# Two graph layers and an attention block on one core: first-layer biases off the TensorE queue, a transposed adjacency as input, and a new order of the work

## The chip, the cores and the metric

One core of one Trainium2 chip. The metric is the device time of one execution in microseconds (us), median over runs.

## The reference

128 graphs of 128 nodes with 384 features each (D = 384). For every graph:

```python
h = relu(layernorm(x))                       # eps 1e-5
for l in (0, 1):                             # two layers of digcn
    u = h @ h.T / sqrt(384)
    a = softmax(u) * adj
    attn = a / (a.sum(-1) + 1e-10)
    ctx = (attn*upper) @ (h@Wl.T + bl) + diag(attn)*(h@Ws.T + bs) + (attn*lower) @ (h@Wr.T + br)
    h = relu((ctx - ctx.mean()) / sqrt(ctx.var() + 1e-12) * ln_w[l] + ln_b[l])
x = x + h
h = relu(layernorm(x))
q, k, v = h@Wq.T, h@Wk.T, h@Wv.T + bv        # 12 heads of 32
a = q @ k.T * 384**-0.5 + adj                # rows that are all zero are masked
x = x + (softmax(a) @ v) @ Wo.T + bo
```

The biases of the digcn layers (`bl`, `bs`, `br`) are not zero.

## The kernel before

The graphs go through a software pipeline written out by hand. One step of it works on six graphs at once: `t` enters, `g1` to `g5` are those that entered one to five steps earlier. Every engine has its own list of calls in its `step` function and runs it in that order, step after step (133 steps, the middle ones in a loop of two steps a turn); semaphores join the lists. So the order of work is the order of the lines in five `step` functions, for TensorE (PE), VectorE (DVE), ScalarE (ACT), GpSimd (POOL) and the DMA queue of SyncE (SP). The eight PSUM banks are shared by hand as well: each PE call first waits for the last reader of its bank.

Float32 values are split into two float16 halves (hi and lo), and a product is three matmuls, `three` (L1130 to L1132): hi·hi, hi·lo, lo·hi. ACT makes the high half (`h_hi_of`, L555; `qk_hi`, L619; `probs_hi`, L627), DVE or POOL the low one (`h_lo_of`, L759; `qk_lo`, L879; POOL `probs_lo`, L494), and a transposing DMA on SP turns both for PE (`turn_h`, `turn_probs`, `turn_o`). `h_lo_of(0, t)` ends the normalisation of the input; `h_turned[0]` says that its halves have landed.

A digcn layer `l` of a graph is on PE: `graph_scores` (9 matmuls of 128 columns), `value_biases` (L1147), three `node_values` (LEFT, SELF, RIGHT; 9 matmuls of 384 columns each) that add onto the biases in PSUM, and `weigh_values` (L1171, two float32 products of four passes). The centred biases are three rows at partitions 0, 32 and 64, with their low halves in the rows below, and a matmul of 32 rows by a constant puts each into its bank:

```python
for w in range(3):
    rows = slice(32 * w, 32 * (w + 1))
    pe.matmul(val_ps[l][w][:, 0:D], bias_one[rows, :], bias_hi[rows, l, :], start=True, stop=False)
```

ACT copies the values to SBUF (`side_values`, L611, for LEFT and RIGHT; `self_copy`, L602). The weights of the edges come from the exponentials (`graph_exp`, ACT), masked by `side_adj`, which DVE makes once per graph (`adj_sides`, L775) from the adjacency that PE has transposed (`transpose_adj`, L1160). POOL multiplies the adjacency by the identity for its diagonal (`diagonal_adj`, L481), and `soft_diagonal` (DVE, L795) reduces it with the exponentials. After `weigh_values` DVE forms the row's total (`total`, L808), its square times a small constant (`total_squared`, L814), the context (`digcn_ctx`, L824), and, with ACT's sum of squares (`squares_of`, L575), the variance (`digcn_var`, L854); POOL raises it to the power -1/2 (`rstd_of`, L466); `digcn_scale` (L860) and `shift` (L834) normalise.

In step `t` PE does layer-0 `graph_scores` of `t`, the rest of layer 0 and all of layer 1's values of `g1`, `graph_scores` of layer 1 and its weighting of `g2`, Q, K, V (`project_qk`, `project_v`) and the head scores (L1197) of `g3`, and the weighting by probabilities and the output projection of `g5`. DVE adds the adjacency to the head scores (`head_scores`, L898, four groups of three heads), adds V's bias (`v_biased`, L886) and writes the output (`output`, L847); POOL makes `x1_bo` (L487).

## Time and profile before

| | |
|---|---|
| median of 3 runs | 2794.02 us (2791.47 to 2796.77) |
| profiled execution | 2791.28 us |
| its span, first to last instruction | 2789.6 us |
| mean granted TensorE clock | 0.99 |
| PE busy | 2667.2 us, 96% |
| DVE busy | 2348.0 us, 84% |
| ACT busy | 2083.4 us, 75% |
| POOL busy | 1151.8 us, 41% |
| DMA queue of SP | 49.6% of 16 engines |

Busy time counts a moment once, even where two instructions of an engine overlap, as matmuls, DVE and ACT instructions do here: an entry's length is longer than what it adds to its queue, and the distance from one start to the next tells the latter. Weights, scales and biases are prepared in the first 70 us.

### The profile page before, as it was taken

The numbers are of one execution on the slowest core, as the hardware profiler recorded it, in microseconds if no ns is written. First come the engines' busy times: TensorE is split into PE (matmuls) and PEld (weight loads), VectorE is DVE, ScalarE is ACT, GpSimd is POOL, SyncE is SP. The second block draws the span as 40 slices with busy tenths as digits, with TensorE's granted clock in tenths as the row PEclk, the third lists the DMA queues.
The fourth block names the chain that finished last, engine by engine and source line by source line (L and its number), as shares of the span: only waits on it lengthen the run. The fifth ranks groups of instructions, "written<-read, shape, count | busy, mean of one in ns | idle before, by whom it ended". The sixth has DMA issues, their size and how long they took to land.

```text
span 2789.6 us, 96458 instructions
## 1 busy us (share of the span) xinstructions
PE 2667.2 (96%) x29696; PEld 1830.8 (66%) x29696; DVE 2348.0 (84%) x10196; ACT 2083.4 (75%) x7819; POOL 1151.8 (41%) x1555
## 2 busy tenths in 40 slices
PE   0899999999999999999999999999999999999994
PEld 0466666666666666666666667666666666666663
DVE  7588888888888888888888888888888888888884
ACT  1377787777777777777777778777777777787774
POOL 0144444444444444444444444444444444444442
PEclk9999999999999999999999999999999999999996
DMA  3256445545455455454555544544555545545544
GB/s 109 44 105 118 107 108 117 108 110 111 108 115 109 108 117 110 109 113 108 114 108 108 117 108 108 117 108 110 111 108 114 109 108 117 110 108 115 108 107 73
DMA packets 917091, 301.35 MB, mean 108 GB/s; under 512 B 830518, under 2 KB 917052, under 8 KB 917052
## 3 DMA queue, kind: packets, MB, share of 16 engines
q1 hardware_dynamic: 916332, 300.87, 49.6%
q8 instruction: 18, 0.29, 0.0%
q14 instruction: 21, 0.17, 0.0%
q10 hardware_dynamic: 720, 0.01, 0.0%
HBM read 74.21 MB, written 25.17 MB: 36 GB/s over the span
## 4 chain that ended last, share of the span: by engine, by line
PE 93%; DVE 3%; DMA 1%; issue 1%; SPq 1%; POOL 0%; ACT 0%; DVEq 0%; POOLq 0%; ACTq 0%
PE bank L1130 26%; PE bank L1131 25%; PE bank L1132 25%; PE bank L1171 12%; PE bank L1197 3%; PE bank L1147 2%; PE bank L1160 1%; PE bank L1164 0%; DMA pT<-prob_hl 0%; DMA hT<-h_split 0%; DVE bounds L713 0%; SPq L372 0%; DVE wd_raw L1046 0%; DVE wd_lo L723 0%; DVE w_sum L1044 0%
## 5 line engine op out<-in xcount | busy, mean ns | idle before, releaser
L1130 PE MATMUL bank<-wd_hi,hT 128*128 128x384 f16 x2304 | 755.0, 328 | 3.9 <-DMA hT<-h_split 3.9
L1131 PE MATMUL bank<-wd_lo,hT 128*128 128x384 f16 x2304 | 753.7, 327 | 0.0
L1132 PE MATMUL bank<-wd_hi,hT 128*128 128x384 f16 x2304 | 753.4, 327 | 0.0
L494 POOL TENSOR_TENSOR prob_hl<-prob,prob_hl 128x384 f16<-128x384 f32 x512 | 500.9, 979 | 242.9 <-ACT prob_hl L627 235.1
L584 ACT ACTIVATE prob<-score_neg,shifted_top 128x128 f32<-128x128 f32 x1536 | 499.1, 392 | 5.2 <-DVE shifted_top L838 5.2
L466 POOL TENSOR_TENSOR rstd<-var,half_neg 128x1 f32<-128x1 f32 x512 | 283.1, 553 | 497.2 <-DVE var L739 271.8
L594 ACT ACTIVATE score_junk<-score_neg 128x128 f32<-128x128 f32 x1536 | 452.5, 301 | 0.0
L898 DVE CUSTOM_DVE_ANT_0 score_neg<-bank,adj_s,scl 128x128 f32<-128x128 f32 x1536 | 438.5, 347 | 1.4 <-issue 1.3
L555 ACT ACTIVATE h_split<-h_nat 128x384 f16<-128x384 f32 x384 | 198.3, 516 | 296.0 <-DVE h_nat L747 292.6
L1130 PE MATMUL bank<-hT,wm_hi 128*128 128x128 f16 x2304 | 394.1, 220 | 2.5 <-DMA hT<-h_split 2.5
L1132 PE MATMUL bank<-hT,wm_lo 128*128 128x128 f16 x2304 | 394.2, 220 | 0.0
L1131 PE MATMUL bank<-hT,wm_hi 128*128 128x128 f16 x2304 | 394.2, 220 | 0.0
L611 ACT ACTIVATE val<-bank 128x384 f32<-128x384 f32 x512 | 248.4, 485 | 170.9 <-PE bank L1132 170.8
L481 POOL TENSOR_TENSOR adj_diag<-adj_in,ident 128x128 f32<-128x128 f32 x128 | 84.8, 663 | 673.7 <-DVE row L795 673.7
L1171 PE MATMUL bank<-val,sides 128*128 128x386 f32 x1024 | 355.5, 490 | 1.3 <-DVE o_nat L936 1.3
L759 DVE SCALAR_TENSOR_TENSOR h_split<-h_nat,h_split 128x384 f16<-128x384 f32 x384 | 213.7, 556 | 156.6 <-ACT h_split L555 156.6
L1132 PEld LDWEIGHTS bank<-wd_hi,hT 128*128 128x128 f16 x2304 | 225.8, 98 | 150.4 <-issue 1.9
L1130 PEld LDWEIGHTS bank<-wd_hi,hT 128*128 128x128 f16 x2304 | 225.2, 98 | 143.7 <-DMA hT<-h_split 4.7
L1131 PEld LDWEIGHTS bank<-wd_lo,hT 128*128 128x128 f16 x2304 | 225.6, 98 | 125.5 <-issue 1.5
L594 ACT ACTIVATION_READ_ACCUMULATOR score_junk<-score_neg 128x1 f32 x1536 | 296.9, 193 | 0.0
L627 ACT ACTIVATE prob_hl<-prob 128x384 f16<-128x384 f32 x512 | 265.6, 519 | 4.1
L1171 PEld LDWEIGHTS bank<-val,sides 128*128 128x128 f32 x1024 | 185.5, 191 | 107.6 <-DVE o_nat L936 1.5
(156 smaller groups left out, 7013.5 us busy)
## 6 DMA issues: line engine op xcount, KB each, us to landing
x_in<-in_x SPq DMA_DIRECT2D x128, 192.0 KB, 2.7
x_res<-in_x SPq DMA_DIRECT2D x128, 192.0 KB, 2.4
out<-out_sb SPq DMA_DIRECT2D x128, 192.0 KB, 1.9
adj_in<-in_adj SPq DMA_DIRECT2D x128, 64.0 KB, 2.2
adj_late<-in_adj SPq DMA_DIRECT2D x128, 64.0 KB, 2.0
pT<-prob_hl SPq DMA_TRANSPOSE x512, 2.8
hT<-h_split SPq DMA_TRANSPOSE x384, 2.7
wd_raw<-in_w_digcn SPq DMA_DIRECT2D x6, 576.0 KB, 8.4
```

Of the source, the lines that this page charges most:

```text
L466: pool.tensor_tensor(rstd[s][:, :], var2[s][:, :], half_neg[:, :], ALU.pow).then_inc(rstd_made[s], 1)
L494: pool.tensor_tensor(prob_hl[:, r, 1], prob[:, r], prob_hl[:, r, 0], ALU.subtract).then_inc(prob_lo_made[r], 1)
L584: ins = act.activation(prob[:, r, c, :], score_neg[:, r, c, :], ACT.Exp, bias=shifted_top[:, r, c:c + 1], scale=-1.0)
L594: ins = act.activation(score_junk[:, r, c, :], score_neg[:, r, c, :], ACT.Copy, accum_out=score_sum[:, r, c:c + 1])
L611: act.activation(val[l][:, side, 0:D], val_ps[l][w][:, 0:D], ACT.Copy, scale=VAL_SCALE).then_inc(val_made[l][side], 1)
L627: act.activation(prob_hl[:, r, 0], prob[:, r], ACT.Copy).then_inc(prob_hi_made[r], 1)
L759: dve.scalar_tensor_tensor(h_split[s][:, 1, :], h_nat[s][:, :], 0.0, h_split[s][:, 0, :], ALU.max, ALU.subtract).then_inc(hT_lo_made[s], 1)
L898: ins = dve.tensor_tensor_reduce(score_neg[:, r, c, :], s_ps[r][:, c * 128:(c + 1) * 128], adj_s[:, :], s_scale_neg, HIGHEST, ALU.add, ALU ...
L1130: pe.matmul(out_ap, a_hi, b_hi, start=first, stop=False)
L1131: pe.matmul(out_ap, a_hi, b_lo, start=False, stop=False)
L1132: return pe.matmul(out_ap, a_lo, b_hi, start=False, stop=last)
L1171: ins = pe.matmul(ctx_ps[l][:, 0:D + 2], sides[l][:, side, :], val[l][:, side, :], start=side == 0, stop=side == 1)
```

## The change

1. The first layer's biases no longer go through PE. They are broadcast over the partitions (`bias0_b`, three rows of 384) and centred and scaled in the prologue. DVE's new `side_values` replaces ACT's copy for layer 0 and adds them for LEFT and RIGHT; ACT copies SELF to `self_raw`, and POOL's new `self_bias` adds the bias. Layer 1 keeps its matmuls and ACT's copies.
2. The adjacency comes transposed and with its diagonal as a 129th column from the host (`adj_turned`). `transpose_adj` is gone, `adj_sides` reads the loaded tile, and `diagonal_adj` copies one column by a product with ones; `soft_diagonal` takes the identity and that column as a scalar.
3. `total` writes into column 384 of the context tile, column 385 holds a small constant, and ACT's sum of squares runs over 386 columns. `total_squared` and `digcn_var` are gone; POOL raises the sum of squares itself, and the factor sqrt(384) is in the LayerNorm weights.
4. All five `step` lists and the table of PSUM banks are new. All of layer 0 now lies in step `t`, V moves from `g3` to `g4`, and DVE's `head_scores` 0, 1 and 2 from `g3` to `g4`.

The core of the diff:

```diff
-        u_ps = [banks[4][:, 0:128], banks[3][:, 0:128]]
-        adjT_ps, expT_ps = banks[6][:, 0:128], banks[0][:, 0:128]
-        val_ps = [(banks[5], banks[4], banks[2]), (banks[3], banks[5], banks[6])]
-        ctx_ps = [banks[3], banks[2]]
-        q_ps, k_ps, v_ps = banks[1], banks[0], banks[4]
+        u_ps = [banks[0][:, 0:128], banks[5][:, 0:128]]
+        expT_ps = banks[3][:, 0:128]
+        val_ps = [(banks[2], banks[7], banks[5]), (banks[1], banks[2], banks[6])]
+        ctx_ps = [banks[5], banks[1]]
+        q_ps, k_ps, v_ps = banks[7], banks[4], banks[5]
...
+            def self_bias(l, g):
+
+                pool.wait_ge(self_copied[l], g.done())
+                if g.back(1).begun():
+                    pool.wait_ge(ctx_made[l], g.back(1).done())
+                pool.tensor_tensor(self_val[l][:, :], self_raw[:, :], bias0_b[:, SELF, :], ALU.add).then_inc(self_made, 1)
...
-                pool.tensor_tensor(adj_diag[:, g.parity, :], adj_in[:, g.parity, :], ident[:, :], ALU.mult).then_inc(adj_diag_made, 1)
+                pool.tensor_tensor(adj_diag[:, g.parity, :], adj_in[:, g.parity, 128:129], one_col[:, :],
+                                   ALU.mult).then_inc(adj_diag_made, 1)
...
-                dve.tensor_tensor(side_adj[:, g.parity, :, :], adjT_ps.unsqueeze(1).broadcast_to([128, 2, 128]),
+                dve.tensor_tensor(side_adj[:, g.parity, :, :], adj_in[:, g.parity, 0:128].unsqueeze(1).broadcast_to([128, 2, 128]),
                                   side_mask[:, :, :], ALU.mult).then_inc(side_adj_made, 1)
...
-                dve.tensor_scalar(weighted_sum[l][:, 1:2], ctx_ps[l][:, D:D + 1], weighted_sum[l][:, 0:1], eps_l[l], ALU.add,
+                if g.back(1).begun():
+                    dve.wait_ge(squares_made[l], g.back(1).done())
+                dve.tensor_scalar(ctx_sb[l][:, D:D + 1], ctx_ps[l][:, D:D + 1], weighted_sum[l][:, 0:1], eps_l[l], ALU.add,
                                   ALU.mult).then_inc(total_step[l][1], 1)
...
+            def side_values(l, side, g):
+
+                w = (LEFT, RIGHT)[side]
+                dve.wait_ge(val_done[l][w], g.done())
+                if g.back(1).begun():
+                    dve.wait_ge(ctx_done[l], g.back(1).done())
+                dve.scalar_tensor_tensor(val[l][:, side, 0:D], val_ps[l][w][:, 0:D], VAL_SCALE, bias0_b[:, w, :], ALU.mult,
+                                         ALU.add).then_inc(val_made[l][side], 1)
...
-            def digcn_var(l, g):
-
-                dve.wait_ge(squares_made[l], g.done())
-                dve.wait_ge(total_step[l][2], g.done())
-                dve.tensor_scalar(var2[1 + l][:, :], squares[l][:, :], 1.0 / D, weighted_sum[l][:, 2:3],
-                                  ALU.mult, ALU.add).then_inc(ctx_var_made[l], 1)
...
+            dve.tensor_scalar(lnw[:, 1, :], lnw[:, 1, :], D ** 0.5, None, ALU.mult)
...
+            own(dve.tensor_reduce(b_sum[:, 1:4], bias0_b[:, :, :], X_AXIS, ALU.add))
...
+            own(dve.tensor_tensor(bias0_b[:, :, :], bias0_b[:, :, :],
+                                  b_mean_neg[:, 1:4].unsqueeze(2).broadcast_to([128, 3, D]), ALU.add))
+            dve.tensor_scalar(bias0_b[:, :, :], bias0_b[:, :, :], val_scale[0], None, ALU.mult)
...
-                                wd_lo[:, l, w, c, :], False, c == C - 1)
+                                wd_lo[:, l, w, c, :], l == 0 and c == 0, c == C - 1)
...
-            def transpose_adj(g):
-                pe.wait_ge(adj_loaded[g.parity], g.loads())
-                pe.transpose(adjT_ps, adj_in[:, g.parity, :], ident[:, :]).then_inc(adjT_done, 1)
```

The new lists show best as instructions. First place, PE from the K projection to the head scores, before (`hT2` is the normalised input of the attention, `hT0` that of layer 0; where "..." stands the same group of matmuls goes on):

```order
L1130 MATMUL bank0<-hT2,wm_hi 128x128 [waits h_turned2,sides_made1]
...
L1130 MATMUL bank4<-hT0 128x128 [waits h_turned0,self_copied0]
...
L1160 MATMUL bank6<-ident,adj_in 128x128 [waits adj_loaded0,val_made11]
L1130 MATMUL bank5<-wm_hi,oT 128x384 [waits o_turned,val_made00]
...
L1130 MATMUL bank4<-wm_hi,hT2 128x384 [waits exp_done0]
...
L1147 MATMUL bank3<-bias_hi,bias_one 128x384 [waits out_made,side_adj_made,total_step0_1]
L1147 MATMUL bank5<-bias_hi,bias_one 128x384
L1147 MATMUL bank6<-bias_hi,bias_one 128x384
L1197 MATMUL bank0<-k_hi,q_hi 128x128 [waits score_made3,q_lo_made,ctx_made1,k_lo_made]
```

and with the change:

```order
L1142 MATMUL bank4<-hT2,wm_hi 128x128 [waits h_turned2,out_made]
...
L1179 MATMUL bank5<-val0,sides0 128x386 [waits val_made00,sides_made0,val_made01]
L1179 MATMUL bank5<-val0,sides0 128x386 [waits val_made01]
L1159 MATMUL bank1<-bias_hi,bias_one 128x384 [waits val_made00,o_step2,total_step1_1]
L1159 MATMUL bank2<-bias_hi,bias_one 128x384
L1159 MATMUL bank6<-bias_hi,bias_one 128x384
L1205 MATMUL bank7<-k_hi,q_hi 128x128 [waits sides_made1,q_lo_made,exp_done0,k_lo_made]
```

Layer-0 scores, the transpose, the output projection and V stood between K and the head scores; now it is layer 0's weighting, and the trio ahead of the scores stays.

Second place, DVE from layer 0's context to the input's low half, before:

```order
L824 SCALAR_TENSOR_TENSOR ctx_sb0<-self_val0,row0,bank3 128x384 [waits ctx_done0,squares_made0,self_copied0,diag_made0]
L801 TENSOR_SCALAR weighted_sum1<-row1 128x1 [waits diag_made1]
L808 TENSOR_SCALAR weighted_sum0<-bank3,weighted_sum0,scl 128x1 [waits ctx_done0,total_step0_0]
...
L886 SCALAR_TENSOR_TENSOR v_sb<-bank4,bv_b 128x384 [waits v_lo_made,v_done]
L729 BN_STATS stats0<-x_in 128x6 [waits x_loaded0]
...
L747 TENSOR_SCALAR h_nat0<-x_in,mean_var0,rstd0 128x384 [waits hT_lo_made0,rstd_made0]
...
L759 SCALAR_TENSOR_TENSOR h_split0<-h_nat0,h_split0 128x384 [waits h_turned0,hT_hi_made0]
```

and with the change (the `L298 MEMSET` opens a group of head scores):

```order
L890 SCALAR_TENSOR_TENSOR k_lo<-bank4,k_hi 128x384 [waits k_hi_made]
L823 TENSOR_SCALAR ctx_sb0<-bank5,weighted_sum0,scl 128x1 [waits squares_made0,ctx_done0,total_step0_0]
L842 SCALAR_TENSOR_TENSOR ctx_sb0<-self_val0,row0,bank5 128x384 [waits ctx_done0,squares_made0,self_made,diag_made0]
L742 BN_STATS stats0<-x_in 128x6 [waits x_loaded0]
L298 MEMSET carrier 1x1 [waits prob_made0,score_summed0,adj_scaled,s_done0]
...
L760 TENSOR_SCALAR h_nat0<-x_in,mean_var0,rstd0 128x384 [waits hT_lo_made0,rstd_made0]
...
L772 SCALAR_TENSOR_TENSOR h_split0<-h_nat0,h_split0 128x384 [waits h_turned0,hT_hi_made0]
```

Layer 0's total and context now stand directly ahead of the next graph's input, which PE takes up in the same step; before, PE took it up one step later.

## Rows read from the trace of the kernel before

**Rows 1.** Busy time by stretch: us, each engine busy (x instructions), clock, DMA.
```profile
2200.00:2600.00 400.00, 400.00 (x4457) 274.80 (x4456) 346.18 (x1539) 310.15 (x1171) 173.80 (x233) 1.00 0.51 112
```

**Rows 2.** Waits of TensorE, whole program: us in total, times, longest us.
```profile
PE bank L1130 <- DMA hT<-h_split: 78.5, 7, 70.3
```

**Rows 3.** Chain that ended last, in order of time: start us, us, what.
```profile
967.29 2.60 PE bank L1171 x8
988.00 2.60 PE bank L1171 x8
...
2520.29 2.60 PE bank L1171 x8
```

**Rows 4.** Timeline of TensorE, one step: start us, us, engine, line, operation.
```profile
1408.09 0.28 PE L1160 MATMUL bank<-ident,adj_in 128*128 128x128 f32 x1
1408.20 0.33 PE L1130 MATMUL bank<-wm_hi,oT 128*128 128x384 f16 x1
...
1416.23 0.33 PE L1132 MATMUL bank<-wd_hi,hT 128*128 128x384 f16 x1
1416.49 0.34 PE L1147 MATMUL bank<-bias_hi,bias_one 32*128 32x384 f16 x3
1416.76 0.23 PE L1130 MATMUL bank<-hT 128*128 128x128 f16 x1
```

**Rows 5.** The same timeline: weighting, Q and K, head scores, end of output projection.
```profile
1401.97 2.76 PE L1171 MATMUL bank<-val,sides 128*128 128x386 f32 x8
1404.57 0.22 PE L1130 MATMUL bank<-hT,wm_hi 128*128 128x128 f16 x1
...
1407.53 0.22 PE L1132 MATMUL bank<-hT,wm_lo 128*128 128x128 f16 x1
...
1409.67 0.33 PE L1130 MATMUL bank<-wm_hi,hT 128*128 128x384 f16 x1
...
1411.24 0.23 PE L1197 MATMUL bank<-k_hi,q_hi 32*128 32x128 f16 x1
```

**Rows 6.** Groups by line, 600 to 2600 us: busy us, mean ns, idle before.
```profile
L759 DVE SCALAR_TENSOR_TENSOR h_split<-h_nat,h_split 128x384 f16<-128x384 f32 x290 | 161.4, 556 | 118.4 <-ACT h_split L555 118.4
...
L886 DVE SCALAR_TENSOR_TENSOR v_sb<-bank,bv_b 128x384 f32<-128x384 f32 x97 | 53.6, 553 | 0.0
...
L854 DVE TENSOR_SCALAR var<-squares,weighted_sum 128x1 f32<-128x1 f32 x192 | 41.1, 214 | 28.4 <-ACT square_junk L575 16.6
...
L814 DVE TENSOR_SCALAR weighted_sum<-weighted_sum 128x1 f32<-128x1 f32 x192 | 40.5, 211 | 0.0
...
L611 ACT ACTIVATE val<-bank 128x384 f32<-128x384 f32 x386 | 187.3, 485 | 113.5 <-PE bank L1132 113.4
...
L487 POOL TENSOR_TENSOR x_bo<-x,bo_b 128x384 f32<-128x384 f32 x97 | 96.3, 993 | 0.0
...
L481 POOL TENSOR_TENSOR adj_diag<-adj_in,ident 128x128 f32<-128x128 f32 x96 | 64.5, 672 | 509.6 <-DVE row L795 509.6
```

**Rows 7.** Timeline of VectorE in the same step.
```profile
1409.97 0.62 DVE L847 SCALAR_TENSOR_TENSOR out_sb<-bank,scl,x_bo 128x384 f32<-128x384 f32 x1 [0.67 <-PE bank L1132]
...
1412.10 0.35 DVE L898 CUSTOM_DVE_ANT_0 score_neg<-bank,adj_s,scl 128x128 f32<-128x128 f32 x1
...
1414.56 0.55 DVE L886 SCALAR_TENSOR_TENSOR v_sb<-bank,bv_b 128x384 f32<-128x384 f32 x1
...
1419.23 0.55 DVE L759 SCALAR_TENSOR_TENSOR h_split<-h_nat,h_split 128x384 f16<-128x384 f32 x1
```

**Rows 8.** DMA issues: KB each, median us from issue to landing.
```profile
hT<-h_split SPq DMA_TRANSPOSE x384, 2.7
```

**Rows 9.** Chain that ended last, prologue.
```profile
59.77 0.97 DVE bias_rows L1114
```

**Rows 10.** One line each, 600 to 2600 us: duration ns min/median/max.
```profile
L759 DVE SCALAR_TENSOR_TENSOR h_split<-h_nat,h_split x290: 547/558/598, 600.2 to 2599.3; 128x384 f16<-128x384 f32 x145
...
L494 POOL TENSOR_TENSOR prob_hl<-prob,prob_hl x388: 902/915/1208, 601.1 to 2595.0; 128x384 f16<-128x384 f32 x194
```

More of the change, by code:

```diff
@@ L248, in two_gnn_blocks @@
         diag_made = [sem(f"diag_made{l}") for l in range(L)]
-        total_step = [[sem(f"total_step{l}_{k}") for k in range(3)] for l in range(L)]
+        total_step = [[sem(f"total_step{l}_{k}") for k in range(2)] for l in range(L)]
         sides_made = [sem(f"sides_made{l}") for l in range(L)]
@@ L252, in two_gnn_blocks @@
         ctx_made = [sem(f"ctx_made{l}") for l in range(L)]
-        ctx_var_made = [sem(f"ctx_var_made{l}") for l in range(L)]
         ctx_scaled = [sem(f"ctx_scaled{l}") for l in range(L)]
@@ L452, in _ @@
             pool.memset(half_neg[:, :], -0.5).then_inc(consts_made, 1)
+            pool.memset(one_col[:, :], 1.0).then_inc(consts_made, 1)
+            for l in range(L):
+                pool.memset(ctx_sb[l][:, :], ROOT_TINY).then_inc(consts_made, 1)
             pool.memset(least[:, :], SMALLEST).then_inc(consts_made, 1)
@@ L600, in self_copy @@
                 if g.back(1).begun():
-                    act.wait_ge(ctx_made[l], g.back(1).done())
-                act.activation(self_val[l][:, :], val_ps[l][SELF][:, 0:D], ACT.Copy,
+                    act.wait_ge(self_made if l == 0 else ctx_made[1], g.back(1).done())
+                act.activation((self_raw if l == 0 else self_val[1])[:, :], val_ps[l][SELF][:, 0:D], ACT.Copy,
                                scale=VAL_SCALE).then_inc(self_copied[l], 1)
@@ L1024, in step @@
+                if g4.exists():
                     top_not_zero(g4)
+                if g5.exists():
+                    output(g5)
+                if g2.exists():
+                    digcn_scale(1, g2)
                 if t.exists():
-                    adj_sides(t)
+                    attn_sides(0, t)
+                    rest_of_total(0, t)
+                if g2.exists():
+                    shift(1, g2)
                 if g3.exists():
                     qk_lo(0, g3)
-                if g5.exists():
-                    output(g5)
@@ L1146, in value_biases @@
                     rows = slice(32 * w, 32 * (w + 1))
-                    pe.matmul(val_ps[l][w][:, 0:D], bias_one[rows, :], bias_hi[rows, l, :], start=True, stop=False)
+                    pe.matmul(val_ps[l][w][:, 0:D], bias_one[rows, :], bias_hi[rows, :], start=True, stop=False)
             def node_values(l, w, g):
```

488 lines of the change are left out of this document (229 added, 259 removed).

## The prediction

> **What bounds the kernel now.** I read the busy times by stretch first, then TensorE's waits, then its own timeline, and only then the other engines. In the steady part PE is busy for all of 400 us, VectorE (DVE) for 346.2, ScalarE (ACT) for 310.2 and GpSimd (POOL) for 173.8 [rows 1]. The reader is to see two things there: PE has no idle time at all, and DVE is not far behind it. PE's waits say the same from the other side: its largest sum, 78.5 us in 7 waits, holds one of 70.3 us, which is the prologue [rows 2]. In the chain of waits the same eight matmuls come back every step: 967.29 and 988.00 are neighbours, 20.71 us apart, and from 988.00 to 2520.29 there are 74 steps, so **a step takes 20.706 us** [rows 3]. In a kernel whose PE never waits, a step can become shorter only by what leaves PE's queue, and it does so only as long as nobody else becomes late.
>
> **What leaves PE.** (1) The three bias matmuls of the first layer. They use 32 rows of the array each and run side by side: a trio shows as one entry of 0.34 us. But what the queue pays is read from the starts around it: the last full matmul starts at 1416.23, the trio at 1416.49, the next matmul at 1416.76. That is 0.53 us between two full matmuls, and without the trio it would be one matmul's 0.163 (nine such take 1.47 us, 1408.20 to 1409.67) [rows 4, 5]. So the trio costs 0.53 - 0.16 = 0.37 us. (2) The transpose of the adjacency starts at 1408.09 and the next matmul at 1408.20: 0.11 us [rows 4]. Both go, once per graph: 128 x 0.48 = **61.2 us**. The step would be 20.706 - 0.478 = 20.23 us. The layer-1 trio stays, and still stands directly ahead of the head scores. What stands ahead of it is now a four-pass float32 product and no longer a float16 one; I take that switch at nothing, between 0 and the 0.1 us by which the trio of the trace starts late (1416.49 against 1416.39) [rows 4], and not below, since nothing there becomes shorter.
>
> **What comes to the others, per step.** DVE gets two scalar_tensor_tensor from PSUM with an SBUF operand, 128x384; the nearest row is v_sb (bank and bv_b) with 553 ns, so +1.11. It loses the two squared totals (211 ns) and the two variance sums (214 ns), -0.85 [rows 6]. Its work goes from 346.2/400 x 20.706 = 17.92 to 18.18 us, 90% of the shorter step: still 2.0 us short of PE. The adjacency sides now read SBUF in place of PSUM: taken as equal. ACT loses two PSUM copies of 485 ns [rows 6]: 16.05 to 15.08 us. POOL gets one 128x384 addition (x_bo: 993 ns) and its 128x128 product (672 ns) becomes one of 128x1, which costs something between nothing and the 672 it had [rows 6]: 9.0 to between 9.3 and 10.0 us. By sums alone PE stays the bound. On the DMA queue the adjacency load grows from 128 to 129 columns and keeps its place far ahead of its reader: nothing.
>
> **Where the new order is tight.** Three hand-overs had microseconds of cover and now have little.
>
> *Q and K.* Now the last K matmul starts at 1407.53 and the head scores at 1411.24, 3.7 us later, with the output and V projections between [rows 5]. After the change only the weighting of layer 0 (half of the 2.60 us from 1401.97 to 1404.57, so 1.30) and the trio's late start (0.10; the scores run beside the trio) stand there: 1.40 us of cover. What must fit in: PE to the reader, at most the 0.30 seen from 1409.67 to 1409.97 [rows 5, 7], ACT's copy 0.485, DVE's k_lo 0.553 [rows 6], and two semaphores, 0.05 each by my estimate: 1.34 to 1.44. Between nothing lost and 0.1 us per step (ACT or DVE a little late); I take 0.05, 6.4 us in all. Nothing can be gained there.
>
> *The first layer's round.* Today a graph's layer 0 reads transposed inputs made long before. In the new order DVE handles the next graph's input only after this graph's ctx, so there is a ring of one step: PE from the first SELF matmul to the end of the weighting (four groups of nine at 1.47, nine narrow ones of scores 0.50, Q and K from 1404.57 to 1407.53 and one more matmul 3.02, and 1.30) = 10.70 [rows 4, 5]; PE to DVE 0.30; DVE from the total to h_lo; the transposing DMA; PE again. For DVE I take the stretch of the trace with nearly the same instructions: v_sb starts at 1414.56, the input's h_split at 1419.23 and ends at 1419.78, 5.22 us. Out go v_sb (0.52 by my estimate from its 0.55), one normalisation, one shift of tops and one small sum (together 0.5), in come the total and ctx (0.8), one group of head scores (three took 2.46, so 0.82) and one small scaling (0.15): 6.0 us [rows 7]. The DMA takes 2.7 us, with 0.2 around it [rows 8]. Ring: 10.70 + 0.30 + 6.0 + 2.9 = **19.9 us** against a step of 20.23. It holds with 0.3 us to spare. The number rests on starts, not on the entries' lengths, which overlap: with three entries of 0.35 for a group of scores the two groups alone would add 0.5 us and break the ring's margin.
>
> *V and the rest of DVE.* After h_lo DVE goes on without a pause until PE's layer-0 results arrive; 2.0 us of idle time per step must be enough for all waits. I take no loss for it and keep it for the range.
>
> **Ends of the program.** The prologue prepares the first layer's biases on 1152 broadcast columns; today's 768-column step took 0.97 us [rows 9]. Three such steps now handle 1152 + 384, and the second LayerNorm weight is scaled: about +2 us. In the fill, layer 0 comes a step earlier, and in the drain V and the head scores a step later. One whole layer-0 block is 4.4 + 0.5 + 1.3 = 6.2 us of PE: 0, between -6 and +6.
>
> **Sum.** 2789.6 - 61.2 + 6.4 + 2 = 2736.8 us of span. The profiled execution took 2791.28, 1.7 above its span: 2738.5. The median of the three runs, 2794.02, lies 2.7 above that execution, so on its scale **2741 us**, a ratio of 0.981.
>
> **The rivals.**
> (A) *PE still the bound, DVE too late at one or two places.* The ring has 0.3 us, K's hand-over none; 2.0 us idle on DVE have to cover waits for ACT (two h_split), PE (three places) and POOL (two rstd). For it: today DVE stands 118.4 us of 2000 at h_split waiting for ACT alone [rows 6], and PE does not care; with shorter leads it would. A loss of 0.15 to 0.35 us per step more gives 2760 to 2786. Against: all of that is within the 2.0.
> (B) *The ring passes today's step, and the kernel is slower.* One mechanism, at one place: PE waits for hT of the next graph. It decides from 20.71 us on, 0.8 above my sum: 0.5 if the scores cost their entries' lengths, and as much again if ACT's h_split or POOL's rstd is late inside DVE's part. At 20.9 it is 128 x 0.2 = 26 us slower than before, near 2820. Against it: three groups of scores really do pass in 2.46 us [rows 7].
> (C) *POOL holds DVE up.* 290 h_split instructions, with two SBUF operands each, took 547 to 598 ns although POOL worked 43% of that time, while POOL's own prob_hl went from 902 up to 1208 ns [rows 6, 10]: if someone yields, it is POOL, and at most 0.3 us. Should POOL's new 0.99 us addition stop DVE for its whole length once per step, DVE would have 19.2 us of work in 20.2; the ring, if it is struck there, would be 20.9: near 2820 as well. The Trainium skill (SBUF — State Buffer, "Who interferes with whom") states such a lock: a DVE instruction with two SBUF inputs and a GpSimd instruction that reads SBUF share an interface, and the second to start blocks until the first ends. By that rule the addition could hold DVE for its length; the trace shows no DVE instruction of h_split held for more than 0.05 us.
> (D) *Nothing comes of it*: the trio's cost returns as the wait at K's hand-over, 0.4 us or more per step; it needs ACT or DVE to be 0.4 late exactly there: 2788 to 2800.
> That the change does not do what it says is excluded by the order of instructions: both are gone from PE's queue.
>
> **Chances.** Forecast (2726 to 2760) 0.68; A 0.20; D within 0.2% 0.03; B 0.06; C 0.03. Without the 6.4 of K's hand-over and with the 6 of the fill it is 2729, and below 2726 I see nothing more to gain. The forecast and most of A are held by **2726 to 2775**; what lies above is 0.2 or a bit less. A difference of 0.2% (5.6 us) is what a measurement of this kernel can tell from none; so faster 0.88, same 0.03, slower 0.09.
>
> **What would show it.** Right: steps of 20.23 to 20.33 us between neighbouring weightings in the chain; PE waits in the steady part under 0.1 us per step, and those at the head scores for k_lo; DVE near 90%, ACT near 75%. The ring is right if the transposed input lands about 0.3 us before SELF. Wrong: PE waiting for hT in every step (A or B, by its length), DVE instructions longer than today beside POOL's addition (C), or a step of 20.7 with a wait of 0.4 at the scores (D).

## The result, and the profile after

| | before | after |
|---|---|---|
| median of 4 runs each | 2793.47 us | 2768.91 us (2768.27 to 2772.27) |
| ratio | | 0.9913, 95% interval 0.9896 to 0.9931 |
| profiled execution | 2791.28 us | 2772.27 us |
| its span | 2789.6 us | 2770.2 us |
| DVE busy | 84% | 95% |
| POOL busy | 41% | 47% |

The kernel is 0.87% faster, 24.6 us on the medians, where the prediction's own sum gave 2741 us, some 52 us less than before. The direction and the range hold; the gain is less than half of the one worked out.

The busy times by stretch, for the stretch of [rows 1] (stretch, length, then PE, PE's weight load, DVE, ACT and POOL with their instructions, granted clock, DMA share, GB/s):

```profile
2200.00:2600.00 400.00, 397.76 (x4457) 275.20 (x4455) 392.16 (x1493) 301.32 (x1161) 199.94 (x255) 1.00 0.53 113
```

Two things stand there. PE was busy for 400.00 of 400 and is now for 397.76: it waits. And DVE, which was to be at 90%, is at 98%. The chain of waits gives the new step (start, length, what; answers to [rows 3]):

```profile
274.91 1.35 PE bank L1179 x4
...
2534.78 1.36 PE bank L1179 x4
```

These are the first layer's weightings of two steps that lie 110 steps apart: 2259.87 / 110 = **20.544 us**, where the sum had 20.23 and, with the allowance at K, 20.28. DVE's work per step is 392.16/400 x 20.544 = 20.14 us, where 18.18 was forecast.

Who is late shows in the waits of TensorE (line waited for: us in total, times, longest), first of the whole program and then, with the fifth line, of 600 to 2600 us alone:

```profile
PE bank L1142 <- DMA hT<-h_split: 78.3, 3, 70.8
PE bank L1205 <- DVE k_lo L890: 17.6, 66, 1.3
PE bank L1142 <- DMA oT<-o_split: 17.2, 5, 5.2
PE bank L1142 <- DMA pT<-prob_hl: 11.6, 3, 6.4
...
PE bank L1205 <- DVE k_lo L890: 10.9, 49, 0.2
```

In the steady part only one kind is left, the head scores (L1205) for K's low half, 49 times in some 97 steps: every second step. The wait for `hT` is the prologue's, 70.8 us against 70.3 [rows 2]. PE's timeline over two neighbouring steps:

```profile
1404.49 1.52 PE L1179 MATMUL bank<-val,sides 128*128 128x386 f32 x4
1405.94 0.34 PE L1159 MATMUL bank<-bias_hi,bias_one 32*128 32x384 f16 x3
1406.50 0.24 PE L1205 MATMUL bank<-k_hi,q_hi 32*128 32x128 f16 x4 [0.22 <-DVE k_lo L890]
...
1426.65 0.34 PE L1159 MATMUL bank<-bias_hi,bias_one 32*128 32x384 f16 x3
1426.67 0.22 PE L1205 MATMUL bank<-k_hi,q_hi 32*128 32x128 f16 x1
```

In the second step the scores start 0.02 us behind the trio; in the first, 0.56 us. The bracket says 0.22 because the trio's modelled end covers the rest; the starts tell it. Part of the 0.54 us is made up, since scores that start late follow each other more closely: measured from trio to trio, a step whose scores start 0.02 behind takes 20.31 us, and one whose scores start 0.56 behind takes 20.71, so 0.40 us is lost. The 97 steps between 600 and 2600 us are of three kinds: 48, every second one, take 20.71 us; of the 49 between them 19 take 20.31, and 30 take 20.42 with the scores 0.27 behind. The average is the 20.544, and by the starts PE loses next to nothing at any other place. Why DVE was late is in its own timeline ahead of that, beside POOL's:

```profile
1403.11 1.12 DVE L802 TENSOR_TENSOR sides<-e_u,side_adj 128x256 f32<-128x256 f32 x1
1404.16 0.20 DVE L814 TENSOR_SCALAR weighted_sum<-row 128x1 f32<-128x1 f32 x1
1404.28 1.14 DVE L852 TENSOR_TENSOR ln_out<-ln_t,lnb 128x384 f32<-128x384 f32 x1
1405.35 0.55 DVE L890 SCALAR_TENSOR_TENSOR q_lo<-bank,q_hi 128x384 f16<-128x384 f32 x1
1405.81 0.54 DVE L890 SCALAR_TENSOR_TENSOR k_lo<-bank,k_hi 128x384 f16<-128x384 f32 x1
```
```profile
1403.07 0.89 POOL L516 TENSOR_TENSOR v_lo<-v_sb,v_hi 128x384 f16<-128x384 f32 x1 [0.60 <-ACT v_hi L657]
1403.91 1.10 POOL L509 TENSOR_TENSOR prob_hl<-prob,prob_hl 128x384 f16<-128x384 f32 x1
```

`sides` takes 0.42 us elsewhere and 1.12 here: it starts 0.04 us after POOL's `v_lo` and ends soon after that does. `ln_out` took 0.558 before and takes 1.14, beside `prob_hl`. Together 1.3 us go ahead of `q_lo` and `k_lo`, which themselves last 0.55 as ever; they read PSUM and one SBUF tile. ACT had K's high half ready at 1404.69 + 0.49 = 1405.18. One step later, the other way round:

```profile
1423.86 0.41 DVE L802 TENSOR_TENSOR sides<-e_u,side_adj 128x256 f32<-128x256 f32 x1
1424.32 1.12 DVE L852 TENSOR_TENSOR ln_out<-ln_t,lnb 128x384 f32<-128x384 f32 x1
1425.42 0.56 DVE L890 SCALAR_TENSOR_TENSOR q_lo<-bank,q_hi 128x384 f16<-128x384 f32 x1
```
```profile
1423.88 1.14 POOL L516 TENSOR_TENSOR v_lo<-v_sb,v_hi 128x384 f16<-128x384 f32 x1 [0.69 <-ACT v_hi L657]
1424.98 1.24 POOL L509 TENSOR_TENSOR prob_hl<-prob,prob_hl 128x384 f16<-128x384 f32 x1
```

Now `sides` was first, by 0.02 us, and it is POOL's `v_lo` that is long, 1.14 for 0.89. Whoever comes second pays. `ln_out` is held here as well, and K's low half is in time all the same: one hold fits ahead of it, two in a row do not. All 19 steps of 20.31 us are of this kind; in the 48 and in the 30, `v_lo` was first, by 0.05 or by 0.20 us, and both are held. Late steps come every second time; that a late step moves DVE against POOL for the next one is a likely reading that no run tests.

### The profile page after: what moved, and what is told of

It reads as the page before. It is cut to its first block, busy times and chain, and to the rows that moved or that the text cites. A ratio compares the mean times of both kernels' runs of the same rounds, so it can differ in the third digit from the quotient of the medians.

```text
span 2770.2 us, 94614 instructions
## 1 busy us (share of the span) xinstructions
PE 2635.9 (95%) x29184; PEld 1815.0 (66%) x29184; DVE 2632.7 (95%) x9943; ACT 1987.9 (72%) x7563; POOL 1306.8 (47%) x1686
## 4 chain that ended last, share of the span: by engine, by line
PE 92%; DVE 4%; issue 2%; DMA 1%; POOL 0%; ACT 0%; SPq 0%; DVEq 0%; POOLq 0%; ACTq 0%
PE bank L1142 26%; PE bank L1144 25%; PE bank L1143 25%; PE bank L1179 12%; PE bank L1205 3%; DVE k_lo L890 1%; PE bank L1172 1%; PE bank L1159 1%; DVE bounds L726 0%; DMA hT<-h_split 0%; DMA oT<-o_split 0%; DVE wd_raw L1055 0%; DVE wd_lo L736 0%; DVE w_sum L1053 0%; POOL prob_hl L509 0%
## 5 line engine op out<-in xcount | busy, mean ns | idle before, releaser
L509 POOL TENSOR_TENSOR prob_hl<-prob,prob_hl 128x384 f16<-128x384 f32 x512 | 540.5, 1056 | 503.8 <-ACT prob_hl L645 503.7
L909 DVE CUSTOM_DVE_ANT_0 score_neg<-bank,adj_s,scl 128x128 f32<-128x128 f32 x1536 | 453.8, 343 | 2.7 <-issue 2.6
L473 POOL TENSOR_TENSOR rstd<-var,half_neg 128x1 f32<-128x1 f32 x256 | 158.2, 618 | 513.5 <-DVE var L752 513.5
L1179 PE MATMUL bank<-val,sides 128*128 128x386 f32 x1024 | 383.1, 496 | 6.6 <-issue 6.6
L572 ACT ACTIVATE h_split<-h_nat 128x384 f16<-128x384 f32 x384 | 185.3, 515 | 211.2 <-DVE h_nat L760 206.5
L772 DVE SCALAR_TENSOR_TENSOR h_split<-h_nat,h_split 128x384 f16<-128x384 f32 x384 | 293.0, 763 | 9.5 <-ACT h_split L572 9.4
L473 POOL TENSOR_TENSOR rstd<-squares,half_neg 128x1 f32<-128x1 f32 x256 | 157.5, 615 | 175.4 <-ACT square_junk L593 175.4
L593 ACT ACTIVATE square_junk<-ctx_sb 128x386 f32<-128x386 f32 x256 | 133.1, 520 | 139.3 <-DVE ctx_sb L842 138.8
```

The costliest lines, as they stand in the source:

```text
L473: pool.tensor_tensor(rstd[s][:, :], (squares[s - 1] if s in (1, 2) else var2[s])[:, :], half_neg[:, :], ALU.pow).then_inc(rstd_made[s], 1)
L509: pool.tensor_tensor(prob_hl[:, r, 1], prob[:, r], prob_hl[:, r, 0], ALU.subtract).then_inc(prob_lo_made[r], 1)
L572: act.activation(h_split[s][:, 0, :], h_nat[s][:, :], ACT.Relu).then_inc(hT_hi_made[s], 1)
L772: dve.scalar_tensor_tensor(h_split[s][:, 1, :], h_nat[s][:, :], 0.0, h_split[s][:, 0, :], ALU.max, ALU.subtract).then_inc(hT_lo_made[s], 1)
L909: ins = dve.tensor_tensor_reduce(score_neg[:, r, c, :], s_ps[r][:, c * 128:(c + 1) * 128], adj_s[:, :], s_scale_neg, HIGHEST, ALU.add, ALU ...
L1179: ins = pe.matmul(ctx_ps[l][:, 0:D + 2], sides[l][:, side, :], val[l][:, side, :], start=side == 0, stop=side == 1)
```

## The experiments

Two theories were set against each other. **H**: POOL instructions that read SBUF and DVE instructions with two SBUF inputs exclude one another, and the 2 us of DVE per step are this. **Rivals**: DVE's new instructions are dearer than priced; or DVE's total load, wherever it lies, is what makes PE wait; or POOL's activity of any kind holds DVE. All runs have 3 rounds beside the kernel before (medians of 2793.1 to 2794.2 us there).

| run | median us | ratio, 95% interval | step us | DVE in 400 us | PE in 400 us |
|---|---|---|---|---|---|
| after | 2768.91 | 0.9913 [0.9896, 0.9931] | 20.544 | 392.2 | 397.8 |
| pool_writes_only | 2740.84 | 0.9813 [0.9797, 0.9829] | 20.307 | 358.8 | 400.0 |
| no_self_bias | 2753.69 | 0.9849 [0.9832, 0.9865] | 20.39 | 390.4 | 399.95 |
| no_shift_top | 2769.08 | 0.9912 [0.9896, 0.9929] | 20.54 | 381.3 | 398.8 |
| v_lo_last | 2749.58 | 0.9845 [0.9829, 0.9861] | 20.338 | 388.1 | 400.0 |
| v_lo_last_no_shift_top | 2741.63 | 0.9816 [0.9800, 0.9833] | 20.307 | 375.5 | 400.0 |
| ln_out_behind_k_lo | 2832.2 | 1.0141 [1.0125, 1.0158] | 21.05 | 382.1 | 390.8 |
| old_order_turned_adj | 2779.4 | 0.9942 [0.9926, 0.9959] | 20.593 | 345.9 | 400.0 |
| old_order_extra_pool | 2792.49 | 0.9999 [0.9989, 1.0008] | 20.71 | 346.0 | 400.0 |
| old_order_add_at_ln_t | 2796.19 | 1.0012 [1.0002, 1.0022] | 20.71 | 357.3 | 400.0 |
| old_order_memsets_at_ln_t | 2794.27 | 1.0002 [0.9993, 1.0012] | 20.71 | 346.2 | 400.0 |

The steps are worked out from the starts of one layer's weighting some 100 steps apart in each trace.

**1. POOL writes and hardly reads.** The five kinds of long POOL instruction (`self_bias`, `scale_adj`, x1_bo, `probs_lo`, `v_lo_of`) become a one-column product and memsets that last about as long; what they compute is left out. POOL's powers and the one-column products still read. Two of the five:

```diff
-                pool.tensor_tensor(self_val[l][:, :], self_raw[:, :], bias0_b[:, SELF, :], ALU.add).then_inc(self_made, 1)
+                pool.tensor_tensor(self_val[l][:, 0:1], one_col[:, :], one_col[:, :], ALU.mult)
+                pool.memset(wd_raw[:, 0, 0, 0, 0:384], 1.0)
+                pool.memset(self_val[l][:, 1:D], 1.0).then_inc(self_made, 1)
...
-                pool.tensor_tensor(v_lo[:, :, 0:HD], v_sb[:, :].rearrange("p (h d) -> p h d", h=H),
-                                   v_hi[:, :, 0:HD], ALU.subtract).then_inc(v_lo_made, 1)
+                pool.tensor_tensor(v_lo[:, 0, 0:1], one_col[:, :], one_col[:, :], ALU.mult)
+                pool.memset(wd_raw[:, 1, 1, 1, 0:300], 1.0)
+                pool.memset(v_lo[:, 1:H, 0:HD], 0.0).then_inc(v_lo_made, 1)
```

> The changed kernel, but each long GpSimd instruction (the four low halves of the probabilities, V's low half, the SELF bias, x1 + bo, the scaled adjacency) is replaced by one product of a single column and memsets of nearly the same total length, which read nothing in SBUF. Left out: those five computations. Theory H (held): a GpSimd instruction that reads SBUF holds back a VectorE instruction that needs a second SBUF input, so VectorE's work grew from the 18.2 us per step that I forecast to 20.1, and that costs the step its gain. Then h_split, ln_out and sides fall back to 0.55, 0.56 and 0.43 us with GpSimd as busy as now (190 to 200 us in 400), VectorE's busy time falls from 392 us in 400 to 355 to 370, and the time from 2769 to 2730 to 2745 us. Theory L (late): the new order's short hand-overs are late by themselves and VectorE's longer entries cost nothing; then the time stays at 2765 or more, whatever VectorE's entries do.

Measured 2740.84 us. By stretch, and then the instructions of three DVE lines in 600 to 2600 us (duration ns min/median/max):

```profile
2200.00:2600.00 400.00, 400.00 (x4489) 278.09 (x4487) 358.79 (x1526) 303.61 (x1161) 190.99 (x645) 1.00 0.53 112
```
```profile
L810 DVE TENSOR_TENSOR sides<-e_u,side_adj x98: 415/418/419, 614.5 to 2584.2; 128x256 f32<-128x256 f32 x98
...
L860 DVE TENSOR_TENSOR ln_out<-ln_t,lnb x98: 546/549/550, 615.0 to 2584.7; 128x384 f32<-128x384 f32 x98
...
L864 DVE TENSOR_SCALAR shifted_top<-top_neg x395: 104/155/935, 602.1 to 2597.4; 128x3 f32<-128x3 f32 x198
```

The same lines in the profile after:

```profile
L802 DVE TENSOR_TENSOR sides<-e_u,side_adj x98: 409/1110/1119, 601.6 to 2594.7; 128x256 f32<-128x256 f32 x98
...
L852 DVE TENSOR_TENSOR ln_out<-ln_t,lnb x98: 1114/1143/1146, 602.8 to 2595.9; 128x384 f32<-128x384 f32 x98
...
L856 DVE TENSOR_SCALAR shifted_top<-top_neg x388: 104/156/914, 609.5 to 2591.5; 128x3 f32<-128x3 f32 x194
```

POOL works nearly as long (191.0 against 199.9), but `sides` and `ln_out` are back at their own lengths, PE has no wait left in the steady part, and DVE's work is 358.79/400 x 20.307 = **18.21 us a step**. The forecast had 18.18. So the new instructions are priced right, and 1.9 of the 20.14 us are holding. `shifted_top`, a tensor_scalar of 128x3 with one SBUF input, is still held, up to 0.94 us, now beside memsets. `h_split` is not quite back, against the expectation: 517/553/818 ns, where it reached 1244 in the profile after. Its entries of 0.8 us stand behind a held `shifted_top`, and so do `v_sb` of up to 808 ns and `side_values` of up to 708, which read PSUM: their ends come 0.15 to 0.3 us later, while their starts keep the distance of some 0.5.

**2. Without the self bias.** ACT copies SELF straight to `self_val`; the SELF bias of layer 0 is left out.

```diff
-                if t.exists():
-                    self_bias(0, t)
...
-                act.activation((self_raw if l == 0 else self_val[1])[:, :], val_ps[l][SELF][:, 0:D], ACT.Copy,
+                act.activation(self_val[l][:, :], val_ps[l][SELF][:, 0:D], ACT.Copy,
```

> The changed kernel without GpSimd's addition of the SELF bias of layer 0 (left out: that bias; ScalarE writes the SELF values directly). Theory H: the h_split that now takes 1.24 us beside it takes 0.55 again, VectorE's busy time falls by 8 to 14 us in 400, and the time by 8 to 35 us, to 2735 to 2761. Theory L: nothing waits long for that addition, so under 4 us change.

Measured 2753.69 us, 15 us less than after, as expected; but DVE is hardly less busy, 390.4 in 400 where some 8 to 14 us less were expected, and that half is a miss: `h_split` still takes up to 1.16 us, now beside a `prob_hl`, and `sides` and `ln_out` are still held (medians of 1108 and 1124 ns). Taking one POOL instruction away did not remove the collisions at `v_lo`; POOL's list stands otherwise against DVE's, and they cost less. PE's starts show what is left: the scores start 0.27 us behind the trio in every second step, which is then 20.42 us long, and in 13 of 97 steps another 0.2 to 0.3 us goes ahead of layer 0's weighting. The run does not tell how much of the 15 us is the addition's own hold.

**3. Without the shift of the tops.** The exponentials take the negative row maximum itself as their offset. The constant factor on the probabilities, which the division by their sum takes out again, is left out.

```diff
-                act.wait_ge(top_shifted[r], g.done())
+                act.wait_ge(score_made[r], g.done())
...
-                                         bias=shifted_top[:, r, c:c + 1], scale=-1.0)
+                                         bias=top_neg[:, r, c:c + 1], scale=-1.0)
...
-                if g4.exists():
-                    shift_top(3, g4)
```

> The changed kernel without VectorE's four small shift_top per step; the exponentials take the row's top itself as bias (left out: the factor 2 to the 14 on the probabilities, which cancels in the division by their sum). Theory H: VectorE loses 4 x 0.33 = 1.3 us per step and gets out of the way, the step goes to about 20.25 to 20.35 us and the time to 2732 to 2748. Theory L: only the exponentials start earlier, by 0.1 to 0.4 us; 0 to 8 us less, 2761 or more.

Measured 2769.08 us: nothing, and so a miss. DVE is 0.55 us a step less busy (381.3 in 400) and PE waits as long. The holding has moved: `ln_out` is free now (541/543/544 ns), `ln_t` is held in its place (605/886/1312), and `sides` in every step (1128/1131/1141). PE now loses its time ahead of layer 0's weighting, 0.14 us in one step and 0.28 in the next; the scores start 0.11 us behind the trio. With this, "less work for DVE is less time" is refuted; the question became where the held instructions stand.

**4. POOL's v_lo behind the two probs_lo.** Everything is computed; one line of POOL's list stands elsewhere.

```diff
                 if g4.exists():
-                    v_lo_of(g4)
                     probs_lo(2, g4)
                     probs_lo(1, g4)
+                    v_lo_of(g4)
```

> The changed kernel with one GpSimd instruction moved: V's low half comes behind the low halves of groups 2 and 1 instead of ahead of them, so that it no longer starts just before VectorE's sides of layer 0. Theory P (place): what costs is not how much VectorE is held but that it is held directly ahead of what TensorE waits for, and every other step both sides (1.12 us instead of 0.42) and ln_out (1.14 instead of 0.55) are held ahead of k_lo, after which the scores start 0.54 us late. With sides free the late start of the scores goes and the step falls from 20.54 to 20.31 to 20.40 us: 2738 to 2752 us. Theory K (the hand-over of K is too short by itself): the low half of the probabilities still holds ln_out or sides, the scores stay late, 2762 or more.

Measured 2749.58 us. The timeline of DVE and POOL in one step:

```profile
1411.56 0.41 DVE L802 TENSOR_TENSOR sides<-e_u,side_adj 128x256 f32<-128x256 f32 x1
1411.89 0.20 DVE L814 TENSOR_SCALAR weighted_sum<-row 128x1 f32<-128x1 f32 x1
1412.02 1.24 DVE L852 TENSOR_TENSOR ln_out<-ln_t,lnb 128x384 f32<-128x384 f32 x1
1413.18 0.54 DVE L890 SCALAR_TENSOR_TENSOR q_lo<-bank,q_hi 128x384 f16<-128x384 f32 x1
1413.65 0.54 DVE L890 SCALAR_TENSOR_TENSOR k_lo<-bank,k_hi 128x384 f16<-128x384 f32 x1
```
```profile
1411.92 0.92 POOL L509 TENSOR_TENSOR prob_hl<-prob,prob_hl 128x384 f16<-128x384 f32 x1 [1.01 <-ACT prob_hl L645]
```

`sides` meets no POOL instruction that has begun, `ln_out` still meets one, and `k_lo` comes just in time: the scores start at most 0.12 us behind the trio, and such steps take 20.31 us like those of run 1. The other half of the steps takes 20.37, with 0.05 us lost ahead of value matmuls behind a graph's scores. DVE is nearly as busy as after the change (388.1 against 392.2) and PE is full, 400.00 with no wait. So of the 28 us between the first run here and the changed kernel, 19 go with one hold of 0.7 us, that of `sides`, where `ln_out` is held behind it just ahead of the K hand-over.

**5. Both together.** The edits of 3 and 4.

> The same move on the kernel without shift_top. Theory P: there ln_t and sides are held (1.17 to 1.31 and 1.13 us) ahead of layer 0's weighting, which then starts 0.14 to 0.29 us late; with V's low half away from there 2736 to 2750 us. Theory K: 2762 or more, as without shift_top alone.

Measured **2741.63 us** (2739.97 to 2744.14), 27 us below the changed kernel and 52 below the one before: the fastest version that still does the reference's work, and the step of run 1, 20.307 us. The edit that was worth nothing alone is worth 8 us here. `sides` is held in every step again (1134/1136/1144 ns), and it costs nothing: `ln_out` behind it is free and `k_lo` in time.

**6. ln_out behind K's hand-over.** The held instruction is moved out of the way of `k_lo`, on DVE.

```diff
                     rest_of_total(0, t)
-                if g2.exists():
-                    shift(1, g2)
                 if g3.exists():
...
                     digcn_ctx(0, t)
+                if g2.exists():
+                    shift(1, g2)
```

> The changed kernel with one VectorE instruction moved: layer 1's shift (ln_out) comes behind layer 0's context instead of ahead of q_lo and k_lo. Theory P: k_lo is no longer behind a held instruction, the scores are in time, and the step falls to 20.31 to 20.40 us unless ln_out now lengthens the ring by its 0.5 to 1.1 us (margin 0.3 by my sum): 2738 to 2760, and if the ring is what limits, TensorE's wait has moved from the scores to hT of the next graph. Theory K: scores stay late, 2762 or more.

Measured 2832.2 us, 1.4% slower than the kernel before: a miss. The wait at the scores is gone, but there is a larger one:

```profile
PE bank L1142 <- ACT val L629: 46.1, 95, 0.6
```

In nearly every step, up to 0.6 us; by the starts 0.65 us a step on average. The way there, on DVE and ACT in one step (L852 is `ln_out`, L760 the input's `h_nat`):

```profile
1415.09 1.11 DVE L852 TENSOR_TENSOR ln_out<-ln_t,lnb 128x384 f32<-128x384 f32 x1
1416.12 0.55 DVE L742 BATCH_NORM_STATS2 stats<-x_in 128x6 f32<-128x384 f32 x1
...
1418.84 0.47 DVE L760 TENSOR_SCALAR h_nat<-x_in,mean_var,rstd 128x384 f32<-128x384 f32 x1
```
```profile
1419.43 0.52 ACT L572 ACTIVATE h_split<-h_nat 128x384 f16<-128x384 f32 x1 [2.46 <-DVE h_nat L760]
1419.86 0.47 ACT L629 ACTIVATE val<-bank 128x384 f32<-128x384 f32 x1
```

`ln_out`, held here as well, delays the next graph's input by over 1 us. ACT stands in order: it waits 2.46 us for `h_nat`, and its copy of layer 1's RIGHT values, whose matmuls were done long before, stands behind that. PE waits for the copy, because its next product, that of the probabilities and V, goes into the same PSUM bank. The next graph's transposed input itself was not what PE waited for: it was issued at 1420.89 and, with 2.7 us to land, was there 0.7 us ahead of SELF at 1424.28.

**7. The turned adjacency alone, in the old order.** Part 2 of the change without its diagonal column.

```diff
-                dve.wait_ge(adjT_done, g.done())
+                dve.wait_ge(adj_loaded[g.parity], g.loads())
...
-                dve.tensor_tensor(side_adj[:, g.parity, :, :], adjT_ps.unsqueeze(1).broadcast_to([128, 2, 128]),
+                dve.tensor_tensor(side_adj[:, g.parity, :, :], adj_in[:, g.parity, :].unsqueeze(1).broadcast_to([128, 2, 128]),
                                   side_mask[:, :, :], ALU.mult).then_inc(side_adj_made, 1)
...
-                    transpose_adj(t)
```

> The kernel before with one part of the change alone: the adjacency comes transposed and TensorE's transpose of it is gone; all lists else as before. By the term of my sum: 128 x 0.11 = 14 us less, 2779 to 2780, with a steady step of 20.60 us and no longer VectorE entries. If that term was wrong (the transpose hidden in the queue), 0 to 5 us less.

Measured 2779.4 us, 14 us below before, and a step of 20.593: 0.113 us for 0.11 forecast.

**8. A useless POOL addition in the old order.** One 128x384 addition of two SBUF tiles behind `diagonal_adj`, its result read by nobody.

```diff
                     diagonal_adj(t)
+                    pool.tensor_tensor(pool_extra[:, t.parity, :], bo_b[:, :], bo_b[:, :], ALU.add)
```

> The kernel before with one useless GpSimd addition of 128x384 from SBUF per step, in a place where GpSimd is idle today. Theory P: VectorE instructions beside it are held (some entries of small scalar operations or of ctx grow by up to 0.9 us, VectorE busier by 5 to 20 us in 400), and the time stays within 4 us of 2794, because the old order has microseconds between VectorE and TensorE there. If any holding costs as much as it holds, 128 x 0.4 to 0.9 = 50 to 115 us slower.

Measured 2792.49 us, no difference, as expected; but no DVE group grew, and that half is a miss. The timeline shows why:

```profile
1404.19 0.61 DVE L826 SCALAR_TENSOR_TENSOR ctx_sb<-self_val,row,bank 128x384 f32<-128x384 f32 x1 [0.26 <-PE bank L1173]
1404.72 0.21 DVE L803 TENSOR_SCALAR weighted_sum<-row 128x1 f32<-128x1 f32 x1
1404.84 0.27 DVE L810 TENSOR_SCALAR weighted_sum<-bank,weighted_sum,scl 128x1 f32<-128x1 f32 x1
1405.03 0.16 DVE L840 TENSOR_SCALAR shifted_top<-top_neg 128x3 f32<-128x3 f32 x1
```
```profile
1404.21 0.82 POOL L520 TENSOR_TENSOR pool_extra<-bo_b 128x384 f32<-128x384 f32 x1
```

Beside the addition DVE had a context that reads PSUM and one SBUF tile, and sums of one column. `shifted_top` starts as it ends.

**9 and 10. The same addition, and two memsets, 2.1 us later in the same list.** Behind the rstd of layer 0, where DVE has `ln_t` and `h_nat`:

```diff
                 if g1.exists():
                     rstd_of(1, g1, ctx_var_made[0])
+                    pool.tensor_tensor(pool_extra[:, t.parity, :], bo_b[:, :], bo_b[:, :], ALU.add)
```
```diff
                 if g1.exists():
                     rstd_of(1, g1, ctx_var_made[0])
+                    pool.memset(pool_extra[:, 0, :], 1.0)
+                    pool.memset(pool_extra[:, 1, :], 1.0)
```

> The kernel before with one more instruction, a GpSimd addition of 128x384 from two SBUF tiles whose result nobody reads, this time directly behind the rstd of the first layer's context. In the profile of before, DVE's ln_t (two SBUF inputs, 612 ns) starts in the same moment, 1405.8 or so, and h_nat of the same layer (two SBUF inputs, 551 ns) 0.66 us after it. Theory H (GpSimd instructions that read SBUF and VectorE instructions with two SBUF inputs exclude one another, and whichever comes second waits for the first to end; the extra addition of the earlier run met none of them, only PSUM readers): ln_t is held, to 1.1 to 1.45 us, or, where the addition comes second, h_nat is held in its place, to 1.0 to 1.25 us; in the groups of 600 to 2600 us the mean of one of the two rises by 0.3 us or more. Rival M (the earlier run shows that the old order's VectorE is simply not held, and what happens in the new order is something of its tiles or banks): both stay within 0.05 us of 612 and 551. The time: under both TensorE keeps its work, since the first layer's h_nat has microseconds of lead in the old order: 2788 to 2800 us; should the hold reach PE it is at most 0.5 us a step, up to 2855.

> The same place, but two GpSimd memsets of 128x384 (about 0.8 us together, nothing read from SBUF) in place of the addition. Theory H: ln_t and h_nat of the layer keep their 612 and 551 ns within 0.05 us, and the time is that of before within 0.2%, 2788 to 2798 us. Rival G (any work of GpSimd holds VectorE): one of the two grows as in the run with the addition.

With the addition:

```profile
L862 DVE SCALAR_TENSOR_TENSOR ln_t<-ctx_sb,rstd,lnw x194: 607/941/1174, 600.2 to 2593.4; 128x384 f32<-128x384 f32 x194
L836 DVE TENSOR_TENSOR h_nat<-ln_t,lnb x97: 542/662/790, 601.4 to 2589.5; 128x384 f32<-128x384 f32 x97
```

With the memsets:

```profile
L863 DVE SCALAR_TENSOR_TENSOR ln_t<-ctx_sb,rstd,lnw x194: 607/614/620, 601.3 to 2594.3; 128x384 f32<-128x384 f32 x194
L837 DVE TENSOR_TENSOR h_nat<-ln_t,lnb x97: 548/551/553, 602.0 to 2589.8; 128x384 f32<-128x384 f32 x97
```

Half of the `ln_t` are the other layer's, which the addition does not meet; those that it meets last 1.17 us (one starts at 1407.90, 0.07 after an addition of 0.83). DVE goes from 346.2 to 357.3 us in 400. With memsets nothing moves. H holds in the old order too, down to reading and writing; at `ln_t` the old order was free of it only because of where its instructions stood. The time stays within 0.2% of before (2796.19 and 2794.27 us), since PE has cover there.

## Why the prediction was wrong in size

The step that failed is the hand-over of K, priced at 0.05 us a step: it costs 0.24, because DVE's instructions ahead of it are held by POOL, and the sum had put that holding at nothing. Span by span: forecast 2736.8 us; 2738.1 in run 1, with the holding gone; 2770.2 with the change. So all but 1.3 us of the miss is one thing. That the 1.3 is so small is in part luck: without holding the step is 0.03 us longer than the forecast's 20.28, 3.7 us in all, and the ends of the program are 2.4 us shorter.

**What leaves PE** held nearly. The step without holding is 20.307 against 20.706: 0.399 us less for the 0.478 forecast, and the transpose alone gave its 0.11. The trio is not where the 0.08 went: it starts 0.42 us behind the weighting's last pass (1405.52 to 1405.94), and a float16 matmul in its place 0.32 (1415.51 to 1415.83), so it is 0.10 late as it was before [rows 4], and the switch that the prediction took at nothing costs nothing. Two other neighbours changed. Layer 0's weighting now follows the narrow matmuls of K: the second of its four passes starts 0.38 us after the first (1404.49, then 1404.87), the others 0.32 to 0.33 apart, as all of them were before; that is 0.05. And the transpose of the exponentials, 0.11 us ahead of the weighting before (1401.86 to 1401.97), is now followed by a float16 matmul, 0.14 on average:

```profile
1412.92 0.31 PE L1172 MATMUL bank<-ident,e_u 128*128 128x128 f32 x1
1413.07 0.33 PE L1142 MATMUL bank<-wm_hi,hT 128*128 128x384 f16 x1
```

That is the other 0.03.

**What comes to the others** is where the holding was left out, and with it rival C as it was weighed. DVE's instructions were priced right (18.21 for 18.18 us), but "90% of the shorter step: still 2.0 us short of PE" left no room for what POOL takes from DVE: 1.9 us of those 2.0. How much it takes does not decide the time, as runs 3 to 5 show; where the held instructions stand does. ACT is at 301.3/400 x 20.544 = 15.5 us for 15.1, POOL at 10.3 for 9.3 to 10.0; neither decided anything.

**Rival C** had the mechanism and the chance of 0.03. Two steps led away from it. The first was a sample: 290 `h_split` of up to 598 ns [rows 10] were read as "DVE isn't held", while none of them met a long POOL instruction with more than 0.1 us to go. What 93 of them did meet is a power of one column (0.55 us, begun up to 0.3 us earlier), and that did not hold them: they took 0.557 to 0.598 us. The second was the other half of the same row, `prob_hl` at up to 1208 ns, read as "POOL yields, and at most 0.3 us". The timeline of the kernel before shows what that was, DVE first and POOL second:

```profile
1411.61 0.56 DVE L834 TENSOR_TENSOR ln_out<-ln_t,lnb 128x384 f32<-128x384 f32 x1
```
```profile
1411.77 1.17 POOL L494 TENSOR_TENSOR prob_hl<-prob,prob_hl 128x384 f16<-128x384 f32 x1 [1.33 <-ACT prob_hl L627]
```

So the lock was in the trace all along, from POOL's side, and a change of both lists could turn it round. The Trainium skill (SBUF — State Buffer, "Who interferes with whom") says just this: the second to start blocks until the first ends, with two SBUF inputs on DVE and a GpSimd instruction that reads. The runs agree for POOL's long instructions: 1.12 for 0.42 us beside a reading instruction, 418 and 549 ns beside writing ones, and 539 to 546 ns in the changed kernel for the new `side_values`, which takes one input from PSUM. For the power of one column they do not agree: it reads SBUF and held none of the 93. The same section of the Trainium skill lists tensor_scalar among the instructions that can enter a mode with both of DVE's ports, and then contend with writes as well; `shifted_top`, up to 0.94 us beside memsets, fits that, though no run here shows the mode. The prediction's price for C (the ring struck, near 2820 us) was wrong nonetheless: the new addition holds an `h_split` (1.24 us), where PE does not wait, and the ring was not struck.

**Where the new order is tight.** *Q and K:* the right place. Without a hold ahead of it the hand-over loses nothing (run 1: the scores start 0.02 us behind the trio in every step), within the 0 to 0.1 allowed; from ACT's `k_hi` to `k_lo` it takes 0.03 us there, where 0.05 was estimated. With one hold it loses nothing either (run 4); with holds of 1.3 us ahead of `k_lo`, 0.40 us in every second step and 0.11 in most of the others. *The first layer's round* was forecast with 0.3 us to spare and has more: DVE from the total (1406.28) to the end of the input's low half (1411.13 + 0.52) 5.37 us for 6.0, the transposing DMA 2.7 as in [rows 8] from its issue at 1411.75, so the input lands at 1414.45, and SELF starts at 1415.83: 1.4 us to spare, of which 0.3 is the longer step. What is tight instead is ACT's list behind that input, as run 6 shows, and the prediction did not see it.

**Rivals A and D.** The time fell into A's 2760 to 2786, "DVE too late at one or two places", with 0.24 us a step of its 0.15 to 0.35; but what A named as the reasons (waits for ACT, for PE, for rstd) were not it, so its time is right by luck. D's wait at the scores is the one that came, at 0.40 us in every second step and not in each, and by the holding and not by ACT. B did not happen. Run 6 reached B's time, past 2820 us, through ACT's queue and not through a wait for `hT`.

**Ends of the program.** What the span has beside 128 steps is 139.2 us before, 140.6 after and 138.8 in run 1, where the forecast had 141.2: nothing to speak of for fill and drain, as taken. PE's first input came 0.5 us later, for the 2 forecast.

## What to carry over

When a change puts instructions of GpSimd and VectorE in a new order, go through both lists side by side and mark each VectorE instruction with two SBUF inputs that can meet a GpSimd instruction that reads; look for the lock in the trace from both sides, since a long GpSimd entry means that the order was lucky. Then ask for each such hold what stands right behind it: here 1.4 to 1.9 us of holding a step cost 1, 9 or 28 us in all, by how much of it stood just ahead of a just-in-time hand-over (runs 5 and 4, and the change), and one line moved in GpSimd's list was worth more than half a microsecond of work taken off VectorE. Leave a margin ahead of every hand-over whose cover is worked out in tenths.

## What the runs showed of the hardware

- A GpSimd instruction of 128x384 that reads SBUF and a VectorE instruction with two SBUF inputs did not run side by side: the second lasted up to 1.24 us, in place of 0.42 to 0.56 on VectorE and of 0.90 on GpSimd. A GpSimd power of one column, 0.55 us long, did not hold one (93 cases in the kernel before, 0.557 to 0.598 us).
- An instruction of VectorE as small as a tensor_scalar of 128x3 takes 0.10 to 0.16 us and was held for up to 0.94, by GpSimd memsets too.
- Which of two instructions goes first was decided by 0.02 to 0.05 us, and with it whether 0.40 us of a step was lost or nothing.
- Head scores that started 0.1 us late cost the step nothing; 0.27 late cost 0.11 us, and 0.56 late 0.40.
- The change of TensorE from matmuls of full height to matmuls of 32 rows cost 0.09 to 0.10 us between starts, after float16 and after a four-pass float32 product alike. The first pass of such a product took 0.38 us instead of 0.32 behind float16 matmuls of 128 columns.
